# A MoE and linear-attention kernel on one core: GpSimd's biases and residual adds go to TensorE and VectorE, the first routing list is built in four pieces, and boundary slots move

## What was changed

- Pairs 0 to 3 of QKV: TensorE adds the bias, by a matmul of ones with bqkv/128 into the same PSUM tile ahead of the projection; ScalarE's copy is all that is left. Pairs 4 to 15 are read out and biased by VectorE. GpSimd's bias is gone.
- beta and gamma with the residual add go from GpSimd to VectorE, at other slots (half of them near the end of stage 1 and at the start of stage 2).
- The scales of the layer norm for the second half of the tokens are computed ahead of the first routing. The table of Tanh is loaded ahead of its use.
- The first list is built before the second half's scores are read, and its `pick` is made in four pieces, each followed by its piece of `hot`, in every list. What gives the blocks' experts (`experts`) is split off from `places` and comes after the list is built.
- The boundary steps of stage 1 and 2 and the recurrence start some slots later.

The diff, whole but for the renaming of semaphores:

```diff
@@ -59,18 +59,17 @@
 O_SCALES_AT = (LAG + 21, LAG + 37)
 O_NORM_AT = (LAG + 22, LAG + 39)
 O_NORM_TILES = (4, 2)
-ADD_ATTENTION_AT = (LAG + 23, LAG + 24, LAG + 25, LAG + 26, LAG + 43, LAG + 45, LAG + 47, LAG + 49)
-AT = {0: dict(scaled=0, pace=6, ranks=2, gap=3, ranked=3, build=(6, 5, 2, 2, 2, 1), chunks=(9, 10, 10, 11), listed=12),
-      1: dict(add=(4, 5, 6, 7), moments=(6, 8), scales=9, mine=(10, 10, 11, 11), theirs=(10, 10, 11, 11), store=(13, 13, 14, 14),
-              xT=(11, 11, 12, 12), xT_evict=(12, 12, 13, 13), proj=(12, 13, 14, 15), proj_evict=(13, 14, 15, 16),
-              squares=(13, 14, 15, 16), scaled=16, pace=7, ranks=18, gap=18, ranked=19, build=(22, 5, 2, 2, 2, 1),
-              chunks=(25, 26, 26, 27), listed=28),
+ADD_ATTENTION_AT = (LAG + 23, LAG + 25, LAG + 27, LAG + 29, NB + 31, NB + 33, NB + 35, NB + 37)
+ADD_BETA_AT = (4, 5, 6, 12, 2 * NB, 2 * NB + 1, 2 * NB + 2, 2 * NB + 3)
+AT = {0: dict(scaled=-1, pace=6, ranks=2, gap=3, ranked=3, build=6, chunks=(8, 9, 10, 11), listed=12),
+      1: dict(add=(5, 7, 9, 10), moments=(10, 11), scales=12, mine=(13, 13, 14, 14), theirs=(13, 13, 14, 14), store=(15, 16, 16, 17),
+              xT=(14, 14, 15, 15), xT_evict=(15, 15, 16, 16), proj=(15, 16, 17, 18), proj_evict=(16, 17, 18, 19),
+              squares=(16, 17, 18, 19), scaled=19, pace=7, ranks=22, gap=22, ranked=23, build=25, chunks=(27, 28, 29, 30), listed=31),
       2: dict(add=(5, 6, 8, 9), moments=(7, 10), scales=12, mine=(13, 14, 15, 15), theirs=(13, 14, 15, 15), store=(16, 17, 18, 18),
               xT=(14, 15, 16, 16), xT_evict=(15, 16, 17, 17), proj=(15, 16, 17, 18), proj_evict=(16, 17, 18, 19),
-              squares=(16, 17, 18, 19), scaled=19, pace=5, ranks=22, gap=22, ranked=23, build=(26, 5, 2, 2, 2, 1),
-              chunks=(29, 30, 30, 31), listed=32)}
-GRU_FROM = (NB + 22, 2 * NB + 25)
-GRU_OUT_AFTER = (8, 12, 16, 18)
+              squares=(16, 17, 18, 19), scaled=19, pace=5, ranks=23, gap=23, ranked=24, build=27, chunks=(29, 30, 31, 32), listed=33)}
+GRU_FROM = (NB + 25, 3 * NB - 4)
+GRU_OUT_AFTER = (10, 13, 16, 18)
 QKV_BANKS = (4, 6)
 G_BANK, U_BANK, X_BANK, Y_BANK = 0, 1, 2, 3
 M_BANK, T_BANK, S_BANK = 3, 4, 7
...
@@ -133,6 +132,7 @@
         big = sb("big", [P, NT * QW])
         w2 = big[:, 0:E * F]
         b2r = big[:, 8192:8192 + HG * S]
+        bqkv_part = wsb[:, 5 * 2 * F:5 * 2 * F + 3 * D]
         scr = sb("scr", [P, 8240])
         fsc = sb("fsc", [P, 2 * F + NHT * F + NXG * ROW + NXT * P + NYB * D])
         b1r = sb("b1r", [E * FC, D])
...
@@ -330,10 +330,10 @@
 
         def bias_wait(engine, u):
 
-            if u < NT // 4:
-                engine.wait_ge(biased_pool, u + 1)
+            if u < QKV_FROM:
+                engine.wait_ge(qkv_read, u + 1)
             else:
-                engine.wait_ge(biased_dve, u - NT // 4 + 1)
+                engine.wait_ge(qkv_biased, u - QKV_FROM + 1)
 
         def xn_wait(engine, l, g):
...
@@ -392,6 +392,8 @@
                 n = s * NB + b
                 wide = (2 * F, F)[s // 2]
                 e = sp.value_load(bex[s][0:1, b:b + 1], min_val=0, max_val=E - 1)
+                if n == NWS - 1:
+                    sp.wait_ge(qkv_psum, QKV_FROM)
                 if n >= NWS:
                     if n - NWS < N0:
                         sp.wait_ge(up_psum, n - NWS + 1)
...
@@ -522,34 +524,8 @@
                 pool.indirect_dma_start(res_d, bass.IndirectOffsetOnAxis(ap=rows[n // NB % 2][:, n % NB:n % NB + 1].bitcast(u32), axis=0),
                                         yb[n % NYB], None).then_inc(y_out[n % NYB], 16)
 
-            def add_beta(g):
-
-                if g == 0:
-                    xn_wait(pool, 0, B - 1)
-                pool.tensor_tensor(out=group(x, g), in0=group(x, g), in1=betab[:].unsqueeze(1).to_broadcast([P, TPS, D]),
-                                   op=ALU.add).then_inc(beta_added, 1)
-
-            def add_attention(g):
-
-                pool.wait_ge(o_normed, (g + 1) * TPS)
-                pool.wait_ge(beta_added, g + 1)
-                o = group(attn_o, g)
-                c.link(pool.tensor_tensor(out=o, in0=o, in1=gammab[:].unsqueeze(1).to_broadcast([P, TPS, D]), op=ALU.mult))
-                pool.tensor_tensor(out=group(x, g), in0=group(x, g), in1=o, op=ALU.add).then_inc(attn_added, 1)
-
-            def bias(u):
-                pool.wait_ge(qkv_raw, u + 1)
-                qk = pair_cols(u, 0, 2 * D)
-                pool.tensor_tensor(out=qk, in0=qk, in1=bqkvb[:, 0:2 * D].unsqueeze(1).to_broadcast([P, 2, 2 * D]), op=ALU.add)
-                for k in range(2):
-                    val = heads(value_cols(2 * u + k), HV)[:, :, 0:HE]
-                    ins = pool.tensor_tensor(out=val, in0=val, in1=heads(bqkvb[:, 2 * D:3 * D]), op=ALU.add)
-                ins.then_inc(biased_pool, 1)
-
             normalise(2)
             normalise(3)
-            for u in range(QKV_FROM):
-                bias(u)
             for n in range(T_AHEAD):
                 fetch(n)
             for s in range(NS):
...
@@ -561,12 +537,6 @@
                     if s < 2 and b < NB:
                         if 0 <= i + 2 < NT and by_pool(i + 2):
                             outer(pool, i + 2).then_inc(kvx_pool, 1)
-                        if s == 0 and 1 <= b <= NT // 4 - QKV_FROM:
-                            bias(b - 1 + QKV_FROM)
-                        if s == 0 and LAG + 8 <= b < LAG + 8 + B:
-                            add_beta(b - LAG - 8)
-                        if n in ADD_ATTENTION_AT:
-                            add_attention(ADD_ATTENTION_AT.index(n))
                     if s == 1 and b == 9:
                         pool.wait_ge(prod_ready, NT)
                         pool.wait_ge(state_psum, B * (TPS - 1))
...
@@ -613,13 +583,15 @@
 
             def to_qkv(u):
 
-                if u >= 2 + NT // 4:
+                if u >= 2:
                     bias_wait(pe, u - 2)
-                elif u >= 2:
-                    pe.wait_ge(qkv_raw, u - 1)
+                if u == 0:
+                    pe.wait_ge(bias_spread, 1)
                 for k in range(2):
-                    t = 2 * u + k
-                    ins = mm(bank[QKV_BANKS[u % 2] + k][:, 0:3 * D], xnT[:, cols(t)], wqkv, start=True, stop=True)
+                    t, out = 2 * u + k, bank[QKV_BANKS[u % 2] + k][:, 0:3 * D]
+                    if u < QKV_FROM:
+                        mm(out, ones[:, 0:P], bqkv_part, start=True, stop=False)
+                    ins = mm(out, xnT[:, cols(t)], wqkv, start=(u >= QKV_FROM), stop=True)
                 ins.then_inc(qkv_psum, 1)
 
             def ranks(s):
...
@@ -887,7 +859,7 @@
                 for k in gru_units(slot, 0):
                     gru(k)
                 for a in range(2):
-                    if slot == GRU_FROM[a] + 7:
+                    if slot == GRU_FROM[a] + 8:
                         xpose_comb(a)
                 for g in gru_outs(slot, 0):
                     gru_out(g)
...
@@ -964,6 +936,7 @@
             root(0, 3)
             evict_xT(0, 2)
             evict_xT(0, 3)
+            fn(idle[:], idle[:], ACT.Tanh)
             for t in range(HT + 1, NT, 2):
                 normalise(0, t)
             evict_qkv(0)
...
@@ -1095,8 +1068,6 @@
                     n = first + b
                     if s < 2 and b < NB:
                         attention_step(n - LAG - 1)
-                    if s == 0 and 1 <= b <= NT // 4 - QKV_FROM:
-                        evict_qkv(b - 1 + QKV_FROM)
                     if s in (1, 2):
                         boundary_evictions(s, b)
                     if b + 2 < NB:
...
@@ -1115,7 +1086,7 @@
                         for k in gru_units(n, 2):
                             gru_raise(k)
                         for a in range(2):
-                            if n == GRU_FROM[a] + 8:
+                            if n == GRU_FROM[a] + 9:
                                 evict_combT(a)
                     if s == 0:
                         for u in EXP_AT.get(b, ()):
...
@@ -1265,6 +1236,10 @@
                                           in1=dest.rearrange("p (e t) -> p t e", e=E), op=ALU.mult)
                     yield v.tensor_reduce(out=dst[:, k * HT:(k + 1) * HT], in_=three(cand), axis=AX.X, op=ALU.add)
 
+            def experts(s):
+
+                eq_, cand, oh1, L2, oh2, scan, dest = rt
+                w0, w1 = wgt[s % 2][:, 0:HT], wgt[s % 2][:, HT:2 * HT]
                 yield v.tensor_tensor(out=three(cmpb), in0=block_at[0:1, :].unsqueeze(2).to_broadcast([1, NB, E]),
                                       in1=r8[2][0:1, :].unsqueeze(1).to_broadcast([1, NB, E]), op=ALU.is_ge)
                 yield v.tensor_reduce(out=bexf[:], in_=three(cmpb), axis=AX.X, op=ALU.add)
...
@@ -1296,14 +1271,14 @@
                 yield v.tensor_tensor(out=low[:], in0=dst[:], in1=base[:], op=ALU.subtract)
```

(75 more changed lines are left out.)

## The program it belongs to

```python
xn = layernorm(x)
# linear attention with 16 heads of 8 channels
q, k, v = split(xn @ Wqkv.T + bqkv)
q = (elu(q) + 1 + 1e-4) / sqrt(8);  k = elu(k) + 1 + 1e-4
num = q . cumsum(k outer v);  den = q . cumsum(k) + 1e-4
att = layernorm((num / den) @ Wout.T + bout) * gamma + beta
# mixture of experts, 8 experts, 2 per token
probs = softmax(xn @ gate_w.T);  topw, sel = top_k(probs, 2);  topw /= sum(topw)
ffn = sum over sel of topw * (up(xn) * gelu(gate(xn))) @ down_w
x = x + att + ffn
# second layer: a 2-layer minGRU, and experts with cosine routing
xn = layernorm(x)
x = x + minGRU(xn) + sum over top-2 experts of p * (gelu(xn @ W1 + b1) @ W2 + b2)
```

## Where the time went without the edit

| | |
|---|---|
| median of 3 runs | 757.76 us (755.3 to 761.58) |
| the profiled execution | 766.51 us, span 764.8 us |
| TensorE matmul busy | 639.8 us (84%) |
| VectorE busy | 496.0 us (65%) |
| ScalarE busy | 287.9 us (38%) |
| GpSimd busy | 445.8 us (58%) |
| chain that ended last, by engine | PE 53%, DVE 21%, issue 8%, DMA 6%, POOL 6%, ACT 3% |

### Profiler output for the unedited kernel

How to read it: one execution, slowest core, us unless ns; L and a number is a source line. 1 busy time by engine, 2 the same in 40 slices (tenths; PEclk the granted TensorE clock), 3 DMA queues, 4 the chain that set the end, 5 groups by cost and what they waited for, 6 DMA issues and landing times.

```text
span 764.8 us, 14887 instructions
## 1 busy us (share of the span) xinstructions
PE 639.8 (84%) x4363; PEld 550.3 (72%) x4363; DVE 496.0 (65%) x977; ACT 287.9 (38%) x697; POOL 445.8 (58%) x422
## 2 busy tenths in 40 slices
PE   1687999989899979997979999788798888787880
PEld 1566778867678857887977888677777667777770
DVE  5671886688989997889669644466569445522222
ACT  3421343225212233323644355345444454343430
POOL 5354753756858656954458545367465363666741
PEclk9955999999989998999989999899999989999995
DMA  7450453434324432844866353655542326564416
GB/s 204 162 182 14 130 154 101 143 102 129 108 73 117 126 104 70 221 131 123 274 198 190 108 152 108 179 155 160 150 129 71 92 84 204 148 184 135 146 50 175
DMA packets 69740, 104.83 MB, mean 137 GB/s; under 512 B 9464, under 2 KB 43552, under 8 KB 69536
## 3 DMA queue, kind: packets, MB, share of 16 engines
q1 hardware_dynamic: 57744, 82.39, 36.4%
q0 software_dynamic: 9984, 20.47, 8.7%
q10 hardware_dynamic: 1936, 1.01, 0.6%
HBM read 87.32 MB, written 16.52 MB: 136 GB/s over the span
## 4 chain that ended last, share of the span: by engine, by line
PE 53%; DVE 21%; issue 8%; DMA 6%; POOL 6%; ACT 3%; DVEq 1%; SPq 1%; ACTq 0%; POOLq 0%
PE ps L796 11%; PE ps L819 10%; PE ps L803 7%; PE ps L660 7%; DMA fsc<-sorted_tokens,tokens 5%; PE ps L646 4%; POOL results L522 4%; POOL fsc L515 3%; PE ps L778 2%; PE ps L604 2%; DVE scr L1394 2%; PE ps L864 2%; DVE fsc L1567 2%; DVE fsc L1572 2%; PE ps L865 1%
## 5 line engine op out<-in xcount | busy, mean ns | idle before, releaser
L522 POOL DMA_INDIRECT results<-fsc,rows x156 | 167.3, 1072 | 197.7 <-ACT fsc L1021 176.0
L515 POOL DMA_INDIRECT fsc<-sorted_tokens,tokens x156 | 156.6, 1004 | 56.3 <-issue 43.4
L796 PE MATMUL ps<-fsc,wsb 128*128 128x128 f32 x1248 | 175.5, 286 | 0.2
L796 PEld LDWEIGHTS ps<-fsc,wsb 128*128 128x128 f32 x1248 | 158.7, 199 | 8.0 <-issue 5.5
L1572 DVE TENSOR_TENSOR fsc<-ps,b1T 128x512 f32<-128x512 f32 x78 | 53.8, 690 | 132.8 <-PE ps L796 128.8
L819 PE MATMUL ps<-big,fsc 128*128 x624 | 88.9, 288 | 12.2 <-issue 6.7
L1031 ACT ACTIVATE fsc<-fsc 128x512 f32<-128x512 f32 x78 | 49.1, 630 | 123.1 <-DVE fsc L1572 123.1
L1021 ACT ACTIVATE fsc<-ps,slot_wgt 128x128 f32<-128x128 f32 x156 | 56.1, 359 | 101.4 <-PE ps L819 101.4
L1010 ACT ACTIVATE fsc<-ps 128x128 f32<-128x128 f32 x156 | 42.7, 274 | 136.8 <-PE ps L778 136.6
L803 PE MATMUL ps<-fsc,wsb 128*128 128x128 f32 x624 | 84.9, 280 | 10.0 <-DVE fsc L1567 9.9
L1567 DVE TENSOR_TENSOR fsc<-ps,fsc 128x512 f32<-128x512 f32 x78 | 53.5, 686 | 59.5 <-PE ps L803 55.3
(11 more groups left out here) (222 smaller groups left out, 898.5 us busy)
## 6 DMA issues: line engine op xcount, KB each, us to landing
wsb<-in_gu SPq DMA_DIRECT2D x78, 512.0 KB, 3.7
wsb<-in_w SPq DMA_DIRECT2D x78, 256.0 KB, 2.8
big<-results SPq DMA_DIRECT2D x24, 256.0 KB, 5.1
sorted_tokens<-xn SPq DMA_DIRECT2D x16, 256.0 KB, 3.2
fsc<-sorted_tokens,tokens POOLq DMA_INDIRECT x156, 2.8
results<-fsc,rows POOLq DMA_INDIRECT x156
x<-in_x SPq DMA_DIRECT2D x4, 512.0 KB, 7.6
dw<-in_dw SPq DMA_DIRECT2D x1, 2048.0 KB, 8.4
```

Of the source, the lines that this page charges most:

```text
L515: pool.indirect_dma_start(xg[n % NXG], None, stores[s % 2], bass.IndirectOffsetOnAxis(ap=tokens[s % 2][:, b:b + 1].bitcast(u32), axis=0))\
L522: pool.indirect_dma_start(res_d, bass.IndirectOffsetOnAxis(ap=rows[n // NB % 2][:, n % NB:n % NB + 1].bitcast(u32), axis=0), yb[n % NYB], ...
L796: ins = mm(bank[at][:, cols(fc)], ws[n % NWS][:, cols(fc)], xgT[n % NXT], start=True, stop=True)
```

## Timing with the edit

| | before | after |
|---|---|---|
| median | 759.67 us (755.3 to 766.15, 4 runs) | 732.94 us (730.77 to 738.29, 4 runs) |
| the profiled execution | 766.51 us, span 764.8 | 734.63 us, span 732.8 |
| TensorE matmul busy | 639.8 us | 630.0 us |
| VectorE busy | 496.0 us | 496.6 us |
| GpSimd busy | 445.8 us | 391.6 us |

The account below looks back on a forecast made before the run. It took a chain ending in the first list to bound the head, then TensorE to bound stages 0 and 1. 757.8 - 4 (head) - 2 (stages 0 and 1) - 3 (recurrence) = about 749 us; 736 to 764 us 8 times in 10.

Parts of the forecast that it names:

- the head's term: Head, before the first gather: 4 us gained, half way between the list ending near 69 us and 56 to 60 us.
- TensorE's bias matmuls: Head: the bias doubles the QKV instructions of four pairs, adding about 9.7 us on TensorE.
- the end of QKV: Head: at half clock, QKV would end near 56 us and the list near 69 us, as before the change.
- stages 0 and 1: Slots 0 to 77: fewer TensorE stalls at the routing, a few new at slots 0 to 3 and 37 to 44; 2 us gained.
- the recurrence's 3 us: Recurrence's second half moves towards stage 3, where VectorE is nearly idle and TensorE has gaps: 3 us gained.
- its last piece: Head: VectorE's last piece of the first list is ready near 54 us instead of 60.
- the earlier layer-norm scales: Head: scales ahead of the routing, so second-half scores need not wait; list built some 8 us earlier.
- 16.5 us more on VectorE: Stages 0 and 1: VectorE takes over 24 operations of about 690 ns; less stretching beside GpSimd keeps its load about equal.
- The row that the forecast argued from: VectorE's 128-column operations, 0.3 us with GpSimd quiet, averaged 1341 ns beside it; such stretching, some 15 us, should mostly go.

## Review

### Why the prediction was wrong

- **The outcome and its main cause.** 749 us was forecast with a range of 736 to 764; the kernel took 732.9 us. The main cause of the gain is the head (all that runs ahead of the first expert block) together with the lists in pieces and the QKV bias off GpSimd: with the boundary's and the recurrence's slots and the residual put back as they were, the kernel still took 738.6 us, where the kernel before took 759.0 us in the same comparison (ratio 0.974, 0.968 to 0.980). In the trace the first list was read at 57.4 us instead of 69.0, and the first block was done 8.5 us earlier. That is about half of these 20 us; where the rest arises is only in part known (last point).
- **The step that failed: the head's term.** For the head the prediction weighed half clock of TensorE (nothing gained) against full clock (list done by 56 to 60 us) and took 4 us, half way. Full clock came: the list's matmuls took 7.3 us instead of 13.4 and ended at 57.2 us. The head's term was 8.5 us at the first block (the first block's result came at 71.5 to 75.3 us in five traces with the new head, at 83.2 and 83.6 in two with the old). The forecast had also let TensorE's bias matmuls push the end of QKV to 56 us if the clock stayed at half. QKV ended at 50.1 us although the clock was at half from 38 to 46 us: TensorE's idle time ahead of it was filled (busy 3.2 of the 10 us from 30 to 40 us before, 9.4 after).
- **The other terms were too small as well.** The head's term explains 4.5 of the 16 us that the forecast was off. For stages 0 and 1 it had 2 us; slots 0 to 77 took 388.1 us after and 400.1 before, 12.0 us less (7.5 against a second trace of the same code, 395.6). For the rest it had the recurrence's 3 us; slots 77 to 155 took 252.2 us and 263.4, 11.2 us less.
- **Why the clock differed.** Before the change TensorE was idle for 3 us ahead of the list, waiting for VectorE, and the list ran at half clock. A kernel without the bias matmuls read its list at 51.2 us; the same kernel with a wait of 3.4 us ahead of the list took 13.46 us for it at half clock and read it at 59.7 us, and took 731.4 us instead of 725.7, with 4.3 of the 8.5 us left at the first block. "TensorE: Matmul & The Clock Gate" in the Trainium skill (section "What's actually happening") says that the clock is set by how busy TensorE has recently been and has only two levels, 1.2 and 2.4 GHz. By that rule a list behind a gap can run at half clock though the gap itself is shown at full, and the trace with the added wait agrees: 1.00 at 44 to 46 us, idle, and 0.50 at 48 to 50 us, busy. Being busy wasn't enough to raise it, though: in the kernel before, TensorE was busy from 40 to 52 us with the clock at 0.50 all that time. So the gap is shown to decide the clock of this list, not to be the only thing that lowers it.
- **What closed the gap.** VectorE's side had to be ready first: its last piece was done at 51.4 us, where 54 was forecast and 60.2 measured before. With only the first list cut into pieces in the kernel before, GpSimd's bias stretched VectorE's instructions (1.55 us instead of 0.48, 2.10 instead of 1.23), a new gap of 2.25 us arose and the list was at half clock again: 757.2 against 756.1 us, no gain. So the pieces need GpSimd quiet, or the earlier place ahead of the second scores, or both; which of the two wasn't tried apart. The forecast gave the earlier layer-norm scales as the reason for an earlier list. They aren't needed: with them computed late, the list was read 1.9 us later and the kernel took 729.5 us.
- **TensorE's bias matmuls.** The prediction put 9.7 us of TensorE time on them; they were busy 9.8 us. Taking them away brought the list 6.2 us earlier and the whole to 725.7 us, 7 us less by the medians. That step had the sign right: this part of the change costs time, and it also isn't needed to keep the clock up.
- **The residual adds.** The forecast was that 16.5 us more on VectorE and the relief from GpSimd cancel. With these adds back on GpSimd the kernel took 731.1 us against 732.9: they cancel, and VectorE's busy time stayed at 496 us from before to after. Slots 22 to 77 got 7.4 us longer, slots 0 to 22 and 77 to 104 6.2 us shorter. The relief is seen in the feature's clamp, 803 and 811 ns in the mean in two traces of the code before, 635 after and 795 with the adds back on GpSimd. The row that the forecast argued from, a product of 128 columns with a mean of 1341 ns, was two instances of which one took 2.39 us; a second trace of the same code doesn't have it (299 ns in the mean of eight, as the 308 after). The "GPSIMD Engine Reference" of the Trainium skill ("Key points") says that GpSimd shares its SBUF interfaces with VectorE where a VectorE instruction has two SBUF inputs or uses a two-port mode. The instructions of 1.55, 2.10 and 2.39 us have two SBUF inputs, and the traces agree that far; the clamp has one, and no run here shows its mode.
- **The recurrence.** 3 us were forecast from moving it into stage 3's gaps. Put back, it moved 9.5 us into slots 104 to 117 and took 10.5 us out of stage 3; the whole was 734.4 us, 1.5 us more, within the spread. In the kernel before, the same move alone gave 756.0 against 759.0 us (ratio 0.996, 0.992 to 1.000), so at most the 3 us. Most of those gaps weren't free. A comparison of slots 104 to 117 alone, 61.4 against 49.5 us, would have taken this for the largest gain of all.
- **The boundary's slots.** The prediction had no term for them. With the old ones (and the recurrence's) the kernel took 738.0 us against 732.9, and slots 54 to 77 94.8 us against 90.0; the intervals of the ratios overlap (0.965 to 0.979 and 0.956 to 0.975), so these 5 us are likely but not settled.
- **What stays open.** The kernel with only the head, the lists and the bias changed gained 20 us by the medians and 9.9 us by the first block. From there to slot 77 it gained nothing sure (395.9 us against 400.1 and 395.6 in two traces of the code before). From slot 104 on it took 158.5 us against 167.9, and 6 of these 9 us lie in slots 104 to 117, where the last list is built: 55.5 us against 61.4, with a granted clock of 1.00 instead of 0.94. A second trace each has the same: 55.6 us with the same lists and slots, 61.5 with the code before. What differs there is the list in pieces, the experts found behind it and a slot or two of the recurrence's steps; which of them does it wasn't isolated.

### What to carry to other kernels

When TensorE's work on the critical path follows a wait for another engine, count twice: a gap of 3 us ahead of the list cost the gap and then 6 us more, since the 7.5 us of matmuls behind it ran at half clock. Of that, 8.5 us at the list, 4.3 us were left at the first block. Ask of each wait whether the producer can be ahead of TensorE, and whether something stretches it (here GpSimd beside VectorE). Moving work to a stage with idle time isn't a gain in itself: look at the sum of the stretch it leaves and of the one it enters, not at the first alone. And look at a stretched instruction in a second trace before building on it: a single one of 2.4 us can be chance.

### What the runs showed of the hardware

- TensorE's clock fell after the gap, not in it, in the kernel with the added wait: granted 1.00 while idle from 44 to 46 us, 0.64 at 46 to 48 us, then 0.50 through the rest of 13.46 us of dense matmul instructions of 78 columns. In the same stretch without the gap they ran at full clock.
- A busy TensorE can stay at half clock for long: 0.50 from 40 to 52 us in the kernel before, busy in all of it.
- Single VectorE instructions beside GpSimd can stop for long: 2.47 us for a comparison of 128 columns and 2.39 us for a product of 128 columns that take 0.29 us alone. They don't do so in every execution.
- Gathers issued while the weight loads ran at 350 to 400 GB/s took 5.3 us until their transpose; without them 2.8 us.
